# Mixed Q, K and V units, elu from one exponential, and reordered loads and turns in a linear-attention block with an FP4 feed-forward net

## What was changed

- wq, wk and wv come from DRAM in blocks that are contiguous for each partition, and the SBUF tiles have the same layout. wq is loaded without a wait for x, and wk and wv after the first four normalisations; further x loads and the halo stores of zeros stand later.
- Where a group is neither the first nor the last, its units go q, k, v, q, k, v for each tile. The normalisation of the next group stands one to two units earlier, and its two sums go to a scratch tile (xqf0) instead of xnb.
- One more matmul of constants (1/128 times 1, over 128 rows) adds one to each Q and K unit in PSUM; ACT takes exp(x + 1 - 1) straight from there, and DVE takes max(min(exp, 1), x + 1). There is no relu.
- The weight jobs are spread over the units up to the middle of the last group, at half the density in that last group.
- In the second stage the turns of w_down stand behind the first turn of h: three before the turn of the next x, four after the second turn of h. TensorE's wait for all weight turns before gate/up becomes one for the rows in use. The loads of wp stand later on POOL. After the last tile the output projection precedes the last down product.

```diff
...
@@ -119,8 +119,13 @@
 
     NSLOT = NJ1 + 2
     unit_slots = {}
+    last_group = (NG - 1) * UPG
     for n in range(LEAD, NSLOT):
-        unit_slots.setdefault((n - LEAD) * (NU - 2) // (NSLOT - LEAD), []).append(n)
+
+        pos = (n - LEAD) * (last_group + UPG // 2) // (NSLOT - LEAD)
+        if pos > last_group:
+            pos = last_group + (pos - last_group) * 2 - 1
+        unit_slots.setdefault(pos, []).append(n)
 
     def job_h(j, s):
         return NJ1 + 4 * j + ((0, 2, 3) if j + 1 < NT else (0, 1, 2))[s]
@@ -130,13 +135,30 @@
 
     x0_job = [n for n, jb in enumerate(jobs) if jb[0] == "x"][0]
     wsrc = {"wd": wd_d, "wg": wg_d, "wu": wu_d}
+
+    def unit(u):
+
+        g_, l = u // UPG, u % UPG
+        if g_ in (0, NG - 1):
+
+            if l < 8:
+                return "q", l, 0
+            return "kkvv"[(l - 8) % 4], 4 * g_ + (l - 8) // 4, l % 2
+        i, r = l // 6, l % 6
+        return ("q", 2 * i + r // 3, 0) if r % 3 == 0 else ("kv"[r % 3 - 1], 4 * g_ + i, r // 3)
+
     kq_before = [0] * (NU + 1)
     v_before = [0] * (NU + 1)
+    last_of = {}
     for u in range(NU):
-        l = u % UPG
-        is_v = l >= 8 and (l - 8) % 4 >= 2
-        kq_before[u + 1] = kq_before[u] + (not is_v)
-        v_before[u + 1] = v_before[u] + is_v
+        kind, i, h = unit(u)
+        kq_before[u + 1] = kq_before[u] + (kind != "v")
+        v_before[u + 1] = v_before[u] + (kind == "v")
+        last_of[kind, i] = u
+
+    def states_after(u):
+
+        return [i for i in range(max(0, 4 * (u // UPG) - 1), 4 * (u // UPG) + 4) if last_of["v", i] + 2 == u]
 
 
     order = []
...
@@ -241,9 +263,9 @@
 
         p1 = ExitStack()
         sb1 = lambda name, shape, dt=F32: p1.enter_context(nc.sbuf_tensor(name, shape, dt))
-        wq = sb1("wq", [P, KC, D], BF16)
-        wk = sb1("wk", [P, KC, D], BF16)
-        wv = sb1("wv", [P, KC, D], BF16)
+        wq = sb1("wq", [P, KC, KC, P], BF16)
+        wk = sb1("wk", [P, 2, KC, 512], BF16)
+        wv = sb1("wv", [P, 2, KC, 512], BF16)
         with nc.sbuf_tensor("xnfm0", [P, KC, 512], BF16) as xnfm0:
             pass
 
...
@@ -483,33 +508,35 @@
             y.sig(e.dma_start(out=convb[:], in_=convb_d), s_dc)
             turn_xn(0)
             turn_xn(1)
-            load_x(3)
-            load_x(4)
             turn_xn(2)
             turn_xn(3)
+            load_x(3)
             load_w(2)
+            load_x(4)
             load_x(5)
             nload = 6
             nw = 3
             for n in range(LEAD):
                 slot(n)
-            y.wait_ge(s_c0, 4)
-            for sq in range(n_seq):
-                for col in (0, HW - PAD):
-                    y.sig(e.dma_start(out=xnfm_d[:, :, sq, col:col + PAD], in_=kvblk[:, 0, :, 0:PAD]), s_halo)
+            y.wait_ge(s_c0, 7)
             store_xn(0)
+            halo = 0
             for u in range(NU):
                 g_, l = u // UPG, u % UPG
                 if g_ + 1 < NG:
-                    if l in (8, 9, 17, 18):
-                        turn_xn(4 * (g_ + 1) + (8, 9, 17, 18).index(l))
+                    if l in (6, 7, 15, 16):
+                        turn_xn(4 * (g_ + 1) + (6, 7, 15, 16).index(l))
                         if nload < NT + 2:
                             load_x(nload)
                             nload += 1
-                    if l == 22:
+                    if l == 20:
                         store_xn(g_ + 1)
                 for n in unit_slots.get(u, []):
                     slot(n)
+                if g_ and l in (5, 13) and halo < 2 * n_seq:
+                    sq, col = halo // 2, (halo % 2) * (HW - PAD)
+                    y.sig(e.dma_start(out=xnfm_d[:, :, sq, col:col + PAD], in_=kvblk[:, 0, :, 0:PAD]), s_halo)
+                    halo += 1
                 if g_ == NG - 1:
                     if l in (10, 12, 14, 16):
                         turn_wd(l - 10)
@@ -557,14 +584,15 @@
             load_q(1)
             for q in range(CLEAD, min(CLEAD + 2, NC)):
                 load_xhc(q)
-            for gk in range(8, DC, 2):
-                turn_wd(gk)
             for j in range(NT + 1):
                 if j:
                     turn_h(j - 1, 2)
                 if j < NT:
                     load_loc(j)
                     turn_h(j, 0)
+                    if j == 0:
+                        for gk in (8, 10, 12):
+                            turn_wd(gk)
                     if j + 1 < NT:
                         n = job_x(j + 1)
                         y.wait_ge(s_out, n + 1)
@@ -581,6 +609,9 @@
                     y.sig(e.dma_start(out=out_t[j - 1], in_=X[:, (NT - 1 + j - 1) % 3, :]), s_so[(j - 1) % 3])
                 if j < NT:
                     turn_h(j, 1)
+                    if j == 0:
+                        for gk in range(14, DC, 2):
+                            turn_wd(gk)
                     y.wait_ge(s_att, j + 1)
                     if j:
                         y.wait_ge(s_p, j)
@@ -604,11 +635,8 @@
             def state(i):
 
                 first, last = i % ST == 0, i % ST == ST - 1
-                u = (i // 4) * UPG + 8 + 4 * (i % 4)
-                t.wait_ge(s_kq, kq_before[u + 2])
-                t.wait_ge(s_ve, v_before[u + 4])
-                if i == 0:
-                    t.wait_ge(s_c0, 2)
+                t.wait_ge(s_kq, kq_before[last_of["k", i] + 1])
+                t.wait_ge(s_ve, v_before[last_of["v", i] + 1])
                 if first and i:
                     t.wait_ge(s_kvc, 8 * (i // ST))
                 for p_ in range(NPAIR):
...
@@ -626,25 +656,25 @@
                 if l == 0:
                     for k in range(2):
                         t.wait_ge(s_tx[k], 2 * g_ + 2)
-                if l < 8:
+                if kind == "q":
                     if g_ == 0 and l % 2 == 0:
                         t.wait_ge(s_wq[l // 2], 1)
                     for kc in range(KC):
-                        ins = e.matmul(ubank(u), wq[:, kc, l * P:(l + 1) * P], xg[:, kc, :], start=(kc == 0), stop=(kc == KC - 1))
+                        ins = e.matmul(ubank(u), wq[:, i, kc, :], xg[:, kc, :], start=(kc == 0), stop=False)
                 else:
-                    i, r = (l - 8) // 4, (l - 8) % 4
-                    w, s_wx = (wk, s_wk) if r < 2 else (wv, s_wv)
-                    h = r % 2
-                    if g_ == 0 and i == 0:
+                    w, s_wx = (wk, s_wk) if kind == "k" else (wv, s_wv)
+                    if i == 0:
                         t.wait_ge(s_wx[h], 1)
+                    ti = i % 4
                     for kc in range(KC):
-                        ins = e.matmul(ubank(u), xg[:, kc, i * P:(i + 1) * P], w[:, kc, h * 512:(h + 1) * 512],
-                                       start=(kc == 0), stop=(kc == KC - 1))
+                        ins = e.matmul(ubank(u), xg[:, kc, ti * P:(ti + 1) * P], w[:, h, kc, :],
+                                       start=(kc == 0), stop=(kc == KC - 1 and kind == "v"))
+                if kind != "v":
+
+                    ins = e.matmul(ubank(u), frac[:], ones[:], start=False, stop=True)
                 t.sig(ins, s_u)
-                if l == 1 and g_:
-                    state(4 * g_ - 1)
-                if l in (13, 17, 21):
-                    state(4 * g_ + (l - 13) // 4)
+                for k in states_after(u):
+                    state(k)
 
 
             def down(j, s, c0, c1):
@@ -674,6 +704,10 @@
                 nh = NH * j + hf
                 n = job_x(j)
                 t.wait_ge(s_ot[n % 3], n // 3 + 1)
+                if j == 0:
+                    for m, (kind, c, _, _) in enumerate(jobs):
+                        if kind in ("wg", "wu") and c * P < c0 + cw:
+                            t.wait_ge(s_ot[m % 3], m // 3 + 1)
                 pr = take_pair(("h", nh))
                 for k, (w, s_done) in enumerate(((wgT_q, s_gg), (wuT_q, s_gu))):
                     for kc in range(KC):
@@ -681,8 +715,6 @@
                                        w[:, kc, c0:c0 + cw], start=(kc == 0), stop=(kc == KC - 1))
                     t.sig(ins, s_done)
 
-            for k in range(3):
-                t.wait_ge(s_ot[k], max(q // 3 + 1 for q in range(NJ1) if q % 3 == k))
             t.wait_ge(s_kq, kq_before[NU])
             t.wait_ge(s_ve, v_before[NU])
             for j in range(NT + 1):
@@ -696,8 +728,9 @@
                 if j < NT:
                     gate_up(j, 2)
                     gate_up(j, 3)
+                if j and j < NT:
+                    t.sig(down(j - 1, 2, 0, 6), s_d)
                 if j:
-                    t.sig(down(j - 1, 2, 0, 6), s_d)
 
                     t.wait_ge(s_xam, j)
                     t.wait_ge(s_wp, 4)
@@ -711,6 +744,8 @@
                         ins = e.matmul(psGU[:, 2 * pr + h, :], ones_sq[:], bp_b[:, h * 512:(h + 1) * 512],
                                        start=False, stop=True)
                     t.sig(ins, s_p)
+                if j == NT:
```

(123 more changed lines are left out.)

## The computation

```python
xn = layernorm(x)                                   # over the 1024 features
q, k, v = xn @ Wq.T, xn @ Wk.T, xn @ Wv.T           # 16 heads of 64
q, k = elu(q) + 1, elu(k) + 1
kv_state = einsum('bhnd,bhne->bhde', k, v); k_state = k.sum(axis=2)
attn = (q @ kv_state) / max(q . k_state, 1e-6)
local = 3-tap depthwise convolution of xn over the tokens, + conv_b
s = (attn + local) @ Wp.T + bp
# fp4_linear: x and w are first quantised in blocks of 16 of the contracted dimension:
#   scale = max|block| / 6, values rounded to 0, .5, 1, 1.5, 2, 3, 4, 6 times scale
h = silu(fp4_linear(xn, w_gate)) * fp4_linear(xn, w_up)     # 2816 wide
out = x + s * silu(fp4_linear(h, w_down))
```

## Where the time went without the edit

| what | value |
|---|---|
| median of three runs | 1718.26 us (1714.57 to 1718.27) |
| the profiled execution, its own time | 1714.97 us |
| its span on the slowest core | 1713.4 us |
| PE / DVE / ACT / POOL busy in the span | 1465.2 / 1158.6 / 801.2 / 1001.3 us |
| in 0 to 80 us: PE / DVE / ACT / POOL busy | 17.9 / 24.5 / 27.4 / 27.7 us, DMA share 0.89 and 0.98 in its halves |
| in 200 to 400 us: PE / DVE / ACT / POOL busy | 154.7 / 146.7 / 143.8 / 110.2 us, DMA share 0.70, granted clock 0.92 |
| in 400 to 600 us: PE / DVE / ACT / POOL busy | 140.2 / 126.3 / 127.1 / 109.1 us, DMA share 0.62, granted clock 0.89 |
| in 800 to 1600 us | PE busy throughout, granted clock 1.00 |
| chain of waits near the end | down 1698.4 to 1702.7, output projection and bias 1702.7 to 1706.6, then a DVE product |

### Profiler output for the unedited kernel

The page is one execution under the profiler, slowest core; times in us unless marked ns, Lnnn a source line. Parts: engine busy times, 40 slices in busy tenths (PEclk is TensorE's granted clock), DMA queues, the critical chain, the costliest instruction groups (busy, mean ns, idle before and its releaser), DMA issues.

```text
span 1713.4 us, 26536 instructions; the slowest of 8 cores (1702.2 to 1713.4 us)
## 1 busy us (share of the span) xinstructions
PE 1465.2 (86%) x7360; PEld 686.6 (40%) x7360; DVE 1158.6 (68%) x1852; ACT 801.2 (47%) x1338; POOL 1001.3 (58%) x672
## 2 busy tenths in 40 slices
PE   0476977866777646999999999999999999999997
PEld 0132433322332222444454454444445444444543
DVE  1566776776676443767777776777777777677764
ACT  3366776776675541433443443443344344343221
POOL 3344555564555562766666676666667667666443
PEclk9988998898898887999999999999999999999999
DMA  8977667767675565454445445445544534444431
GB/s 163 196 204 193 189 176 194 186 166 184 183 163 168 117 120 111 95 108 111 91 104 118 88 104 116 90 95 110 111 91 104 114 91 100 110 99 86 93 76 48
DMA packets 407539, 217.03 MB, mean 127 GB/s; under 512 B 341344, under 2 KB 383328, under 8 KB 407392
## 3 DMA queue, kind: packets, MB, share of 16 engines
q1 hardware_dynamic: 388736, 198.55, 49.1%
q0 software_dynamic: 9440, 8.39, 3.5%
q10 hardware_dynamic: 9216, 8.39, 1.5%
HBM read 110.15 MB, written 47.97 MB: 92 GB/s over the span
## 4 chain that ended last, share of the span: by engine, by line
PE 65%; issue 7%; ACT 7%; DVE 6%; DMA 5%; SPq 5%; POOL 5%; ACTq 0%; POOLq 0%; DVEq 0%
PE psGU L680 35%; PE psD L660 18%; PE psGU L709 6%; DMA xnfm<-xnb 3%; PE psR L633 3%; POOL O L359 3%; DVE Y L333 2%; SPq L450 2%; DVE Y L335 2%; ACT relu L924 2%; ACT expo L928 2%; ACT xnb L871 1%; DMA W<-wd 1%; SPq L499 1%; PE psGU L733 1%
## 5 line engine op out<-in xcount | busy, mean ns | idle before, releaser
L359 POOL TENSOR_TENSOR O<-Y,bscale 128x768 bf16<-128x768 f32 (+1 forms) x196 | 367.8, 1876 | 358.4 <-DVE Y L335 358.4
L351 ACT ACTIVATE psC<-Y 128x512 f32<-128x512 f32 (+1 forms) x392 | 217.9, 573 | 449.8 <-POOL Y L342 338.6
L342 POOL TENSOR_TENSOR Y<-Y,brs 128x1024 f32<-128x1024 f32 (+1 forms) x127 | 237.4, 1869 | 264.8 <-DVE brs L326 256.7
L660 PE MATMUL psD<-wdT_q,hqfm 128*128 128x512 bf16 x1408 | 328.8, 383 | 30.0 <-DMA hqfm<-O 30.0
L680 PE MATMUL psGU<-wgT_q,xqf 128*128 128x512 bf16 (+1 forms) x1536 | 337.1, 363 | 13.7 <-ACT v_tm L918 11.0
L680 PE MATMUL psGU<-wuT_q,xqf 128*128 128x512 bf16 (+1 forms) x1536 | 335.6, 362 | 0.0
L333 DVE SCALAR_TENSOR_TENSOR Y<-psC,Y 128x512 f32<-128x512 f32 (+1 forms) x392 | 256.9, 655 | 91.7 <-ACT psC L351 88.3
L335 DVE SCALAR_TENSOR_TENSOR Y<-psC,Y 128x512 f32<-128x512 f32 (+1 forms) x392 | 260.5, 665 | 41.9 <-DVE Y L333 1.4
L680 PEld LDWEIGHTS psGU<-wgT_q,xqf 128*128 128x128 bf16 x1536 | 149.0, 98 | 168.5 <-issue 16.5
L633 PE MATMUL psR<-xnfm,wq 128*128 128x512 bf16 x512 | 134.8, 428 | 94.6 <-DMA xnfm<-xnb 84.7
L680 PEld LDWEIGHTS psGU<-wuT_q,xqf 128*128 128x128 bf16 x1536 | 150.2, 98 | 154.2 <-issue 0.3
(11 more groups left out here) (66 smaller groups left out, 1327.1 us busy)
## 6 DMA issues: line engine op xcount, KB each, us to landing
X<-x SPq DMA_DIRECT2D x63, 512.0 KB, 4.6
out<-X SPq DMA_DIRECT2D x32, 512.0 KB, 2.6
W<-wg SPq DMA_DIRECT2D x22, 512.0 KB, 4.7
W<-wu SPq DMA_DIRECT2D x22, 512.0 KB, 4.4
xhc<-xnfm_d SPq DMA_DIRECT2D x64, 128.5 KB, 3.0
W<-wd SPq DMA_DIRECT2D x16, 512.0 KB, 6.5
qfm_d<-qst ACTq DMA_DIRECT2D x64, 128.0 KB, 2.6
xnfm_d<-xnfm SPq DMA_DIRECT2D x8, 1024.0 KB, 6.1
```

The lines of the kernel that those rows point to most:

```text
L342: g.sig(g.e.tensor_tensor(yv(n)[:, 0:width].rearrange("p (b k) -> p b k", k=16), src.rearrange("p (b k) -> p b k", k=16), brs[:, n % 2, 0: ...
L351: a.sig(a.e.activation(c[:, 0:w], yv(n)[:, lo:lo + w], AF.Abs, scale=SHIFT), s_abs)
L359: g.sig(g.e.tensor_tensor(O[:, n % 3, 0:width].rearrange("p (b k) -> p b k", k=16), yv(n)[:, 0:width].rearrange("p (b k) -> p b k", k=16), ...
L660: ins = e.matmul(psD[:, h * 512:(h + 1) * 512], hqfm[:, m % 3, c, :], wdT_q[:, gk, h * 512:(h + 1) * 512], start=(gk == 0), stop=(gk == DC ...
```

## Forecast, written ahead of the run

The prediction saw no engine full in the projections, with DVE busiest and waiting for ACT, then TensorE nearly full. Gains of 17 + 50 + 15 + 3 = 85 us took 1718.3 to 1633 us, range 1595 to 1675 us.

## On the chip

The kernel now needs 3.3% less time.

The changed kernel takes 1661.1 us (median of four runs) against 1717.3 us. The ratio is 0.9669, with a 95% interval from 0.9644 to 0.9695: about 57 us less. A difference of two ratios becomes microseconds by multiplying it with 1717 us.

What follows compares the result with a forecast made beforehand.

Steps and rivals of the forecast that it cites:

- four terms: Whole kernel: the gains forecast for start (17 us), projection loop (50 us), change of stage (15 us) and tail (3 us).
- The sum: Whole kernel: 17 + 50 + 15 + 3 = 85 us less, from 1718.3 to 1633 us.
- The loop: Projections of Q, K and V: 50 us net of 126.5 us of waits for the exponential and x turns.
- should mostly vanish: Projection loop: DVE's 99.7 us wait for ACT's exponential, 0.8 us per unit, mostly goes with relu and its handshake.
- TensorE's wait for turns of x: Projection loop: 26.8 us of TensorE waiting, to be relieved by x turns starting two units earlier.
- a credit given to the mixed order: Projection loop: mixing spreads costly Q and K units among cheap V units; no size of its own.
- the busiest engine of this stretch: Projection loop, 80 to 600 us: no engine is full and DVE is the busiest; no gain attached.
- The start: Before the first matmul: it comes near 41 us instead of 57.9 us, 17 us less.
- the loads of K and V weights would come late enough: Start: late K and V loads, with long runs and no held-back POOL descriptor work, help give 17 us.
- The change of stage: Between projections and second stage: TensorE's waits of 10.95 and 24.82 us shrink, 15 us less.
- The tail: End of kernel: 3.9 us of output projection move ahead of the last down product, silu exposed; 3 us less.
- The slower side: Projection loop: engines keep pace as DMA binds, added matmuls cost 50 us, about 1735 us; chance of slower 0.03.

## Afterwards

### Why the time fell inside the range and two of its four terms were far off

**The main cause.** Of the 57 us gained, the relu taken out of the chain of each Q and K unit is the largest part: with relu and its exponential put back, and the matmul of constants out again, the changed kernel took 37 us more (ratio to the kernel before 0.9886 instead of 0.9669). The earlier sums, normalisation and turns of the next group cost 15 us when undone, and the old spread of the weight jobs about 7 us. These overlap: the new elu alone on the kernel before gave 23 us, not 37, since the waits for turns of x (26.0 us on TensorE) stayed and took part of it. Single parts undone add up to more than the whole in such a case, so none of these numbers is a share of 57 us.

The kernel's time is that of one core out of eight, and some of it is chance. The stretch from the first matmul to the first gate/up (the loop), read on all eight cores of one execution of each kernel, is steadier (us):

| kernel | slowest core | median of eight (lowest to highest) |
|---|---|---|
| before | 551.9 | 550.8 (543.2 to 552.2) |
| before, with the new elu alone | 533.7 | 524.9 (523.8 to 533.7) |
| changed | 502.6 | 502.4 (498.8 to 505.7) |
| changed, relu put back | 537.3 | 537.0 (533.7 to 539.8) |
| changed, a spare ACT instruction behind each exponential | 520.1 | 514.3 (508.9 to 520.1) |
| changed, sums, normalisation and turns at the old places | 519.8 | 510.2 (504.9 to 519.8) |
| changed, weight jobs spread to the end | 511.3 | 508.7 (507.2 to 511.3) |
| changed, old order of units | 502.3 | 503.8 (499.6 to 508.1) |

**The sum** was 85 us, and 57 us were measured: inside the range, but two of the four terms gave 5 us of their 32.

**The loop: 50 us forecast, 49.2 us measured.** The size was right, but the picture of where it came from only in part, so that it came so near is partly luck. The step that failed is that DVE's 99.7 us wait for the exponential "should mostly vanish": it was still 89.1 us in the changed kernel. TensorE's wait for turns of x fell as said, from 26.8 to 2.5 us. But two waits that the forecast never named fell more than DVE's: TensorE's before state products, for ACT's copies of V, from 42.2 to 5.7 us, and DVE's for ACT's rounding copies, from 29.1 to 1.3 us. With the new elu alone both stayed (40.4 and 31.4 us), so they went with the rest of the change; with the sums, normalisation and turns at their old places 28.6 us of the first came back.

relu acts in two ways. With an idle instruction of 566 ns put behind each exponential, where nobody waits for its result, the loop grew by 11.9 us in the median of eight cores and by 17.5 us on the slowest, a third to a half of the 34.6 us that relu in its old place costs. So time on ACT, whose list holds units, rounding and normalisation in order, counts although ACT was busy only 71.9% of the time in the kernel before (143.8 of 200 us in the middle of the loop). The rest is put down to relu's place ahead of DVE's turn; that is a difference of two kernels and wasn't isolated further. And a credit given to the mixed order was empty: with the old order the loop took 502.3 us on the slowest core and 503.8 us in the median, as good as the same.

The forecast also took DVE for the busiest engine of this stretch. From 80 to 600 us TensorE was busy 383.2 us, DVE 354.4 us and ACT 352.0 us: none full, and DVE not first.

**The start: 17 us forecast, 6.0 us measured at the first matmul.** The turns of x did start 11 us earlier (16.06 instead of 27.08 us), as forecast, but they then took 31.5 us in the queue. The step that failed is that the loads of K and V weights would come late enough: those of wk were issued at 25.93 us and shared the DMA engines with the turns. With wk and wv held back the first matmul came at 35.97 us. A second step, that the first matmul sets the pace, fails too: in that run its 15.9 us were all but lost, among other things to DVE's waits for parts of w_down (12.03 and 15.16 us), and the first gate/up came 1.4 us earlier in the median of eight cores. The first state product, a later mark, moved from 108.51 to 96.42 us in the changed kernel, 12 us; between the marks lies, among other things, the store of zeros into the halo, which in the kernel before held the SP queue for 15.37 us there, but what its move gave wasn't measured. The Trainium skill, in "Trainium Kernel Development and Optimization", section Key Constraints, says that DMAs issued from the SP, ACT and POOL queues run on the same 16 DMA engines and interleave. The runs agree: POOL's weight loads lengthened SP's turns from 16.1 to 31.5 us, and the DMA share in the first 80 us is 0.98 and above in the changed kernel.

**The change of stage: 15 us forecast, none measured on the slowest core.** From the first gate/up to the third tile's it took 89.5 us after and 88.5 us before; in the medians of eight cores the time from the first gate/up to the end fell by 6.7 us, of which 2.7 us are the tail, so about 4 us. The 4.1 us less idle time ahead of gate/up (10.95 to 6.82 us) came too, but they are part of the loop above. The 24.82 us wait before the first down product did fall to 1.13 us, but 18.71 us appeared one product later, before gate/up of the second tile. The step that failed took the wait for a matter of where the turns of w_down stand in the queue. With the turn of the second tile's x put first, that wait went and one of 20.50 us stood before the next down product, for the turns of w_down. What the DMA engines did meanwhile shows more: the change had moved the loads of wp there (issued at 583.68 us), and from 590 to 605 us they moved 1.89 MB, while the queue with all the turns moved 0.22 MB. The turn of x was issued at 587.35 us and landed 20.64 us later, together with the last of them. On the one core of this kernel where it went out no later than the loads it landed after 8.4 us, and 5.5 us of waiting stood before the next down product instead. On eight cores of the kernels with one part changed back or an idle instruction added, where it went out 0.2 to 0.6 us ahead of the loads, it landed after 4.8 to 8.2 us. How much a better place for the loads of wp would give stays open, as no run has it.

**The tail: 3 us forecast, 2.7 us measured**, as the time from the third tile's gate/up to the end. The output projection now runs before the last down product. It fills part of TensorE's wait for the last h (4.84 us before; 2.60 us now stand ahead of the projection), and the silu that it used to cover, 1.03 us on ACT, is exposed:

```profile
1644.06 1.73 PE psGU L742 x8
1645.78 0.22 PE psGU L744
1646.00 2.60 PE psD L690 x12
...
1648.74 1.03 ACT g_sb L1014
...
1649.94 1.24 DVE g_sb L864
```

(The end of the chain of waits of the changed kernel: start, duration, work.)

**The slower side** was that the engines keep their pace, DMA binds, and the added matmuls cost 50 us. It did not come: the DMA share in the loop rose from 0.65 to 0.76 with the same bytes in less time, so 0.65 had not been a limit. The granted clock over the loop rose from 0.90 to 0.96 as TensorE stood less, and behind each of the 128 matmuls of constants the next matmul started about 0.2 us later. Their cost was not measured by itself.

### What to carry to other kernels

Where several engines run one list each in order and none is full, ask of every instruction both whose wait it lengthens and how long it holds its own engine's list: of what an instruction in the chain cost here, a third to a half came from its time on ACT alone. A wait that disappears is a gain only if the next thing needed is ready: before counting one, look up what the next product waits for, when that lands, and which loads run on the DMA engines until then. Where the slowest of eight cores sets the time, read a stretch on all of them: with the normalisation and turns put back the slowest one lost 17.2 us of loop and the median 7.8 us. Undo the parts of a change one by one and also try the largest alone on the old kernel, since the difference between the two (37 and 23 us here) shows how much of it needs the rest.

### What the hardware showed beyond the expectation

- An exponential that reads PSUM with a bias from a tile took 671 ns for 128x512; one that reads SBUF, without that bias, took 630 ns. So dropping relu (581 ns) saved 540 ns of ACT for each unit.
- Four turns of x of 128x1024 took 16.1 us in the SP queue while the loads of wk and wv were held, and 31.5 us while they ran.
- A turn of the second tile's x issued 3.7 us behind the first of four loads of wp on POOL's queue landed after 20.64 us; on another core of the same execution, issued in the same moment as that load, it landed after 8.4 us.
- DVE took as long for max(min(exp, 1), x) as for max(x + 1, exp): 667 and 666 ns against 673 and 675 ns.
